# Combine weights from tanh in an adaLN block with top-two routing

**Trace summary.** One profiled execution on the slowest core, in us unless ns is written; L12 is line 12 of the kernel. 1 busy time (PEld: TensorE's weight loads), 2 busy tenths in 40 slices (PEclk: granted clock), 3 DMA queues, 4 the chain that ended last, 5 costly groups with the idle time before them and its releaser, 6 DMA issues.

```text
span 243.0 us, 3747 instructions; the slowest of 8 cores (237.2 to 243.0 us)
## 1 busy us (share of the span) xinstructions
PE 195.3 (80%) x1263; PEld 127.0 (52%) x1263; DVE 170.7 (70%) x373; ACT 108.6 (45%) x214; POOL 139.4 (57%) x224
## 2 busy tenths in 40 slices
PE   6697067999999786968727978898978939699994
PEld 6455013434589675924202333343434939599992
DVE  3274899999699863053955778778895576976990
ACT  2125400000120045153513878778689556555760
POOL 2132399595699992030043667678577354465992
PEclk9679655999999997597975999999999997979998
DMA  6200000000000000211680222012220500006001
GB/s 141 57 0 0 1 0 3 0 1 0 0 0 3 0 0 0 56 77 43 167 177 3 67 65 65 19 51 66 67 66 3 151 24 0 0 7 171 3 0 43
DMA packets 10162, 9.71 MB, mean 40 GB/s; under 512 B 1312, under 2 KB 8544, under 8 KB 10144
## 3 DMA queue, kind: packets, MB, share of 16 engines
q1 hardware_dynamic: 9856, 9.09, 14.0%
q10 hardware_dynamic: 288, 0.39, 0.6%
HBM read 8.02 MB, written 1.46 MB: 39 GB/s over the span
## 4 chain that ended last, share of the span: by engine, by line
DVE 36%; PE 33%; DMA 10%; POOL 8%; issue 5%; ACT 5%; SPq 1%; DVEq 0%; POOLq 0%; ACTq 0%
DVE negm L1135 8%; POOL act_lo L698 6%; DVE sh L1057 4%; DVE sprod L1055 4%; PE psum L1353 3%; DMA ks<-score_rows 3%; PE psum L1494 3%; DMA wmod_sb<-wmod 3%; PE psum L1313 3%; PE psum L1534 2%; DVE tb L1038 2%; DVE lm L1029 2%; DMA cb_first<-combine_rows 2%; PE psum L1563 2%; DVE tmp L1028 2%
## 5 line engine op out<-in xcount | busy, mean ns | idle before, releaser
L1135 DVE TENSOR_REDUCE negm<-psum 128x1 f32<-128x512 f32 x64 | 40.8, 685 | 14.7 <-PE psum L1494 13.2
L698 POOL TENSOR_TENSOR act_lo<-hid,act_hi 128x256 fp32r<-128x256 f32 x36 | 28.6, 818 | 16.4 <-ACT act_hi L892 16.3
L843 ACT ACTIVATE ex<-psum 128x1024 f32<-128x1024 f32 x32 | 31.8, 1020 | 8.1 <-PE psum L1519 7.8
L1494 PE MATMUL psum<-ks,qs 64*128 64x512 bf16 x64 | 22.7, 404 | 4.8 <-DMA ks<-score_rows 4.4
L1534 PE MATMUL psum<-ex,v_ext 128*32 128x256 f32 x256 | 21.3, 406 | 2.6 <-ACT ex L843 2.5
L1563 PE MATMUL psum<-h_hi,w_hi 128*128 128x256 f32 x72 | 21.7, 302 | 0.5 <-DVE hid L1237 0.4
L1237 DVE TENSOR_TENSOR hid<-psum,ex 128x256 f32<-128x256 f32 x36 | 15.0, 418 | 8.7 <-ACT ex L881 8.5
L1564 PE MATMUL psum<-h_hi,w_lo 128*128 128x256 f32 x72 | 21.0, 291 | 0.0
L1565 PE MATMUL psum<-h_lo,w_hi 128*128 128x256 f32 x72 | 21.0, 291 | 0.0
L892 ACT ACTIVATE act_hi<-hid 128x256 fp32r<-128x256 f32 x36 | 15.0, 416 | 13.1 <-DVE hid L1244 12.0
L1346 PE MATMUL psum<-amp,ident 128*128 128x512 f32 x16 | 11.7, 883 | 9.5 <-POOL amp L624 9.5
(11 more groups left out here) (258 smaller groups left out, 459.7 us busy)
## 6 DMA issues: line engine op xcount, KB each, us to landing
w_raw<-w_experts SPq DMA_DIRECT2D x9, 384.0 KB, 3.3
cb_first<-combine_rows SPq DMA_DIRECT2D x8, 128.0 KB, 3.3
ex<-combine_rows SPq DMA_DIRECT2D x8, 128.0 KB, 3.3
score_rows<-parts SPq DMA_DIRECT2D x2, 288.0 KB, 2.9
qs<-score_rows SPq DMA_DIRECT2D x2, 288.0 KB, 5.7
ks<-score_rows SPq DMA_DIRECT2D x2, 288.0 KB, 7.2
wmod_sb<-wmod ACTq DMA_DIRECT2D x1, 384.0 KB, 6.7
score_rows<-parts SPq DMA_DIRECT2D x2, 192.0 KB, 2.4
```

Source lines behind the costliest of these rows:

```text
L698: pool.tensor_tensor(act_lo[:, u % NA, :], hid[:, u % NH, :], act_hi[:, u % NA, :], ALU.subtract).then_inc(s_alo, 1)
L843: act.activation(ex[:, n % NX], psum[:, 3 + 2 * (n % 2):5 + 2 * (n % 2), :], ACT.Exp, scale=SCALE).then_inc(s_ex, 1)
L1135: dve.tensor_reduce(negm[:, w % 2, i // 2, i % 2:i % 2 + 1], ring_bank(u), AX, ALU.max, negate=True).then_inc(s_rel_dve, 1)
L1494: pe.matmul(dst, qs[head(g), p, tt * P:(tt + 1) * P], ks[head(g), p, :], start=True, stop=True, tile_position=(64 * g, 0)).then_inc(s_ring, 1)
```

**Timings so far.**

| | before |
|---|---|
| time, median of 3 | 245.37 us (244.4 to 246.79) |
| profiled execution | 244.72 us, its slowest core's span 243.0 us |
| spans of the 8 cores | 237.2 to 243.0 us |
| TensorE busy | 195.3 us (80%) |
| VectorE busy | 170.7 us (70%) |
| GpSimd busy | 139.4 us (57%) |
| ScalarE busy | 108.6 us (45%) |
| first matmul of the experts (core 2) | 185.94 us |
| chain that ended last | VectorE 36%, TensorE 33%, DMA 10%, GpSimd 8% |

**Reference program.**

```python
h2 = rmsnorm(X, norm2_w).reshape(B * S, d)
logits = h2 @ router_w
probs = jax.nn.softmax(logits, axis=-1)
topw, topi = jax.lax.top_k(probs, TOP_K)
topw = jax.nn.softmax(topw, axis=-1)
combine = jnp.sum(jax.nn.one_hot(topi, N_EXPERTS, dtype=h2.dtype) * topw[..., None], axis=1)
shared = swiglu(h2, sh_gate, sh_up, sh_down)
gate = jnp.einsum('td,edf->etf', h2, e_gate)
up = jnp.einsum('td,edf->etf', h2, e_up)
eout = jnp.einsum('etf,efd->etd', jax.nn.silu(gate) * up, e_down)
spec = jnp.einsum('etd,te->td', eout, combine)
return X + (shared + spec).reshape(B, S, d)
```

**Change tried.** All weights come from tanh in place of exp: with t = tanh(x/2), exp(x) is (1+t)/(1-t), and the two shares are 0.5 - 0.5 t and 0.5 + 0.5 t of the difference. The second largest logit goes into the same tanh instruction as the logits. The power on GpSimd for half 1 is gone, and both halves use ScalarE. `best_logit` takes in `find_first` and the search of the second largest, `find_second` prepares sum and difference of the two selections, and after the last tanh two VectorE instructions are left where there were six. `TAIL` has other places for nearly all steps, `LAG` is 9 and not 10, and the second value of `FIRST_WEIGHED` 6 and not 5. The constant `e_base` with its memset is left out as well.

```diff
@@ -61,10 +61,10 @@
     GP = 3
     GC = DH + 1
     NM = NE * NF
-    LAG = 10
+    LAG = 9
     NA = 8
     NGU = 4
-    FIRST_WEIGHED = (3, 5)
+    FIRST_WEIGHED = (3, 6)
     WPARTS = 2
 
     rows_dram = nc.dram_tensor("score_rows", [2, NP - PLACED, 2, DH, len(QPART), T], BF16, kind="Internal").ap()
...
@@ -295,6 +294,9 @@
         h2T = fb("h2T", [P, T])
         rt = fb("rt", [P, 5, TPH, E])
         r1 = fb("r1", [P, 8, TPH])
+        lg_less = fb("lg_less", [P, TPH * (E + 1)])
+        less, second = lg_less[:, 0:TPH * E].rearrange("p (t e) -> p t e", e=E), lg_less[:, TPH * E:]
+        th = fb("th", [P, 3, TPH * (E + 1)])
         comb = fb("comb", [P, TPH, E])
         combT = fb("combT", [TPH * E, P])
         h2_hi = fb("h2_hi", [P, T], F32R)
...
@@ -385,12 +387,11 @@
 
 
 
-        TAIL = (("context_rows", 1, 3), ("output_projection", 6, 4), ("residual", 6, 4), ("rms", 7, 6),
-                ("rms_root", 7, 6), ("rms_scale", 9, 7), ("h2_rows", 13, 8), ("h2_rest", 14, 10),
-                ("logits", 15, 10), ("best_logit", 15, 11), ("logits_exp", 15, 11), ("find_first", 17, 11),
-                ("find_second", 20, 11), ("difference", 22, 12), ("difference_exp", 23, 12),
-                ("block_residual", 24, 24), ("shares", 24, 13), ("combine", 25, 14),
-                ("combine_rows", 29, 17), ("combine_out", 30, 17))
+        TAIL = (("context_rows", 1, 4), ("output_projection", 3, 5), ("residual", 4, 5), ("rms", 5, 6),
+                ("rms_root", 5, 6), ("rms_scale", 7, 8), ("h2_rows", 9, 10), ("h2_rest", 10, 10),
+                ("logits", 11, 11), ("best_logit", 12, 11), ("logits_tanh", 12, 12), ("find_second", 14, 12),
+                ("difference", 16, 13), ("difference_tanh", 17, 14), ("block_residual", 20, 21),
+                ("combine", 19, 14), ("combine_rows", 21, 17), ("combine_out", 22, 17))
         LAST_SLOT = max(at for _, at, _ in TAIL)
         FIRST_TAIL = (NP + 2) * NU + 4
 
...
@@ -707,9 +707,6 @@
                 elif kind == "rms_root":
                     mine = slice(a * TPH, (a + 1) * TPH)
                     root(s_rms2, (a + 1) * TPH, sums[:, mine], 1, rstd_f[:, mine], s_rms2s)
-                elif kind == "difference_exp" and a == 1:
-                    pool.wait_ge(s_dd, 2)
-                    pool.tensor_tensor(r1[:, 5, :], e_base[:, 0:TPH], r1[:, 4, :], ALU.pow).then_inc(s_de, 1)
                 elif kind == "block_residual":
 
                     mine = slice(a * TPH, (a + 1) * TPH)
...
@@ -910,12 +907,12 @@
                     squares(a)
                 elif kind == "h2_rows":
                     h2_rows_out(a)
-                elif kind == "logits_exp":
+                elif kind == "logits_tanh":
                     act.wait_ge(s_lgm, a + 1)
-                    act.activation(rt[:, 1], rt[:, 0], ACT.Exp).then_inc(s_lge, 1)
-                elif kind == "difference_exp" and a == 0:
-                    act.wait_ge(s_dd, 1)
-                    act.activation(r1[:, 5, :], r1[:, 4, :], ACT.Exp).then_inc(s_de, 1)
+                    act.activation(th[:, 0], lg_less[:, :], ACT.Tanh, scale=0.5).then_inc(s_lge, 1)
+                elif kind == "difference_tanh":
+                    act.wait_ge(s_dd, a + 1)
+                    act.activation(r1[:, 5, :], r1[:, 4, :], ACT.Tanh, scale=0.5).then_inc(s_de, 1)
                 elif kind == "silu":
                     silu(a)
                 elif kind == "hidden":
...
@@ -1170,52 +1167,46 @@
             def wide(i):
                 return r1[:, i, :].unsqueeze(2).broadcast_to([P, TPH, E])
 
+            def first_of(pick):
+                link(dve.tensor_reduce(r1[:, 1, :], pick, AX, ALU.max))
+                link(dve.tensor_tensor(pick, pick, wide(1), ALU.is_equal))
+
             def best_logit(h):
                 u = ("logits", h, 0)
                 dve.wait_ge(s_ring, place_of[u] + 1)
                 lg = ring_bank(u)[:, 0:TPH * E].rearrange("p (t e) -> p t e", t=TPH)
                 link(dve.tensor_reduce(r1[:, 1, :], lg, AX, ALU.max))
-                link(dve.tensor_tensor(rt[:, 0], lg, wide(1), ALU.subtract))
+                link(dve.tensor_tensor(less, lg, wide(1), ALU.subtract))
                 dve.sem_inc(s_rel_dve, 1)
+                link(dve.scalar_tensor_tensor(rt[:, 2], less, 0.0, rank[:, :, :], ALU.is_ge, ALU.mult))
+                first_of(rt[:, 2])
+                link(dve.scalar_tensor_tensor(rt[:, 3], rt[:, 2], -3e38, less, ALU.mult, ALU.add))
+                link(dve.tensor_reduce(second, rt[:, 3], AX, ALU.max))
                 dve.sem_inc(s_lgm, 1)
 
-
-            def first_of(pick):
-                link(dve.tensor_reduce(r1[:, 1, :], pick, AX, ALU.max))
-                link(dve.tensor_tensor(pick, pick, wide(1), ALU.is_equal))
-
-            def find_first():
-                link(dve.scalar_tensor_tensor(rt[:, 2], rt[:, 0], 0.0, rank[:, :, :], ALU.is_ge, ALU.mult))
-                first_of(rt[:, 2])
-
             def find_second():
-
-                link(dve.scalar_tensor_tensor(rt[:, 3], rt[:, 2], -3e38, rt[:, 0], ALU.mult, ALU.add))
-                link(dve.tensor_reduce(r1[:, 3, :], rt[:, 3], AX, ALU.max))
-                link(dve.tensor_tensor(rt[:, 4], rt[:, 3], wide(3), ALU.is_equal))
+                link(dve.tensor_tensor(rt[:, 4], rt[:, 3], second.unsqueeze(2).broadcast_to([P, TPH, E]), ALU.is_equal))
                 link(dve.tensor_tensor(rt[:, 4], rt[:, 4], rank[:, :, :], ALU.mult))
                 first_of(rt[:, 4])
+                link(dve.tensor_tensor(rt[:, 0], rt[:, 2], rt[:, 4], ALU.add))
+                link(dve.tensor_tensor(rt[:, 1], rt[:, 4], rt[:, 2], ALU.subtract))
+                link(dve.tensor_scalar(rt[:, 0], rt[:, 0], 0.5, None, ALU.mult))
 
             def difference(h):
 
                 dve.wait_ge(s_lge, h + 1)
-                link(dve.tensor_reduce(r1[:, 2, :], rt[:, 1], AX, ALU.add))
+                link(dve.tensor_scalar(th[:, 1], th[:, 0], -1.0, 1.0, ALU.mult, ALU.add))
+                link(dve.reciprocal(th[:, 1], th[:, 1]))
+                link(dve.scalar_tensor_tensor(th[:, 2], th[:, 0], 1.0, th[:, 1], ALU.add, ALU.mult))
+                link(dve.tensor_reduce(r1[:, 2, :], th[:, 2, 0:TPH * E].rearrange("p (t e) -> p t e", e=E), AX, ALU.add))
                 link(dve.reciprocal(r1[:, 2, :], r1[:, 2, :]))
-                link(dve.tensor_tensor(rt[:, 1], rt[:, 1], rt[:, 4], ALU.mult))
-                link(dve.tensor_reduce(r1[:, 4, :], rt[:, 1], AX, ALU.add))
-                link(dve.scalar_tensor_tensor(r1[:, 4, :], r1[:, 4, :], 1.0, r1[:, 2, :], ALU.subtract, ALU.mult))
+                link(dve.scalar_tensor_tensor(r1[:, 4, :], th[:, 2, TPH * E:], 1.0, r1[:, 2, :], ALU.subtract, ALU.mult))
                 dve.sem_inc(s_dd, 1)
 
-            def shares(h):
+            def combine(h):
                 dve.wait_ge(s_de, h + 1)
-                link(dve.tensor_scalar(r1[:, 6, :], r1[:, 5, :], 1.0, None, ALU.add))
-                link(dve.reciprocal(r1[:, 6, :], r1[:, 6, :]))
-                link(dve.tensor_tensor(r1[:, 7, :], r1[:, 5, :], r1[:, 6, :], ALU.mult))
-
-            def combine():
-                link(dve.tensor_tensor(rt[:, 2], rt[:, 2], wide(6), ALU.mult))
-                link(dve.tensor_tensor(rt[:, 4], rt[:, 4], wide(7), ALU.mult))
-                link(dve.tensor_tensor(comb[:, :, :], rt[:, 2], rt[:, 4], ALU.add))
+                link(dve.scalar_tensor_tensor(rt[:, 1], rt[:, 1], 0.5, wide(5), ALU.mult, ALU.mult))
+                link(dve.tensor_tensor(comb[:, :, :], rt[:, 0], rt[:, 1], ALU.add))
                 dve.sem_inc(s_cm, 1)
 
             def combine_out(h):
...
@@ -1264,16 +1255,12 @@
                     h2_rest(a)
                 elif kind == "best_logit":
                     best_logit(a)
-                elif kind == "find_first":
-                    find_first()
                 elif kind == "find_second":
                     find_second()
                 elif kind == "difference":
                     difference(a)
-                elif kind == "shares":
-                    shares(a)
                 elif kind == "combine":
-                    combine()
+                    combine(a)
                 elif kind == "combine_out":
                     combine_out(a)
                 elif kind == "silu":
```

More of the change, by code:

```diff
@@ L93, in adaln_block @@
         minus_half = sb("minus_half", [P, NT])
-        e_base = sb("e_base", [P, NT])
         st6 = sb("st6", [P, NT, 6])
@@ L574, in _ @@
             pool.memset(minus_half[:, :], -0.5).then_inc(s_const, 1)
-            pool.memset(e_base[:, :], 2.718281828459045).then_inc(s_const, 1)
             for e in range(E):
                 pool.memset(rank[:, :, e:e + 1], float(E - e)).then_inc(s_const, 1)
-            pool.wait_ge(s_const, 4 + E)
+            pool.wait_ge(s_const, 3 + E)
             def root(s_from, value, src, small, dst, s_to):
```

**Forecast.** TensorE was taken to bound the expert stage, losing time to waits for tail steps. Gains of 2.8 + 1.6 + 2.0 less 1.5 give 4.9 us, with the shorter lag 5.4: 240.0 us, range 236.5 to 243.3 us.

**After the run.** The kernel now needs 2.8% more time.

The changed kernel takes 249.75 us (median of 4 runs, 249.67 to 251.8) where the kernel before takes 245.69 us in the same runs (244.4 to 246.79). The ratio is 1.028, with a 95% interval of 1.022 to 1.034: slower by 2.8%. The ratio is of undisturbed runs alone, so the changed kernel's 251.8 us is left out of it. It is not the quotient of the two medians, which is 1.017; the two profiled executions give 1.021. So the sign is clear, and the size lies at 2 to 3%.

What follows compares the result with a forecast made beforehand.

Steps and rivals of the forecast that it cites:

- the price of moving half 0's steps into the attention windows: Attention windows: some 17 routing instructions of half 0 cost about 3.4 us on VectorE, 1.5 us of it on the path.
- the residual of half 1: GpSimd in the expert stage: moved ahead of its unbroken 12.69 us run, so GpSimd won't become the bound at the end.
- the half clock in the expert stage: TensorE after its waits for half 1: clock 0.50 loses 2.4 us in all, of which about 2 come back.
- The stop for half 1's rows: TensorE in the expert stage, waiting 3.83 us for half 1's scaled rows: about 1 us left, 2.8 us gained.
- The second stop: TensorE in the expert stage, waiting for half 1's combine weights: from 2.11 to about 0.5 us, 1.6 us gained.
- the shorter `LAG`: Lag cut from 10 to 9: a little gain, taking the summed gain from 4.9 to 5.4 us.
- The 1.87 us wait: VectorE's wait for half 0's combine weights in the expert stage: goes, with weights ready about two attention windows earlier.
- The rival: Tanh in neither exp's nor silu's table: eight 1.28 us loads, not two; near 249 us; no separate chance given.

**Why the prediction was wrong.**

The main cause is where the tail steps of half 0 went. With tanh, the shorter chain behind it and all of half 1's new places kept, and only half 0's places put back, the kernel took 241.62 us beside 246.07 us of the kernel before, a ratio of 0.988; with half 0's new places it takes 249.75 us, a ratio of 1.028 (1.017 by the medians). The attention windows grew from 66.2 to 75.9 us (mean of the cores) and the expert stage shrank from 57.0 to 52.4 us.

The forecast was 240.0 us. The time lies outside the range of 236.5 to 243.3 us, and on the other side of no change.

**The failed step: the price of moving half 0's steps into the attention windows, "that costs about 3.4 us on VectorE, of which I count 1.5 on the path".** The attention windows lost 9.7 us. Three things were missed, and a fourth added to them.

1. The root on GpSimd. Half 0's root moved from behind the split of a window's row maxima to ahead of it. The step list is taken in order by every engine, so GpSimd waited 2.06 us for ScalarE's squares and TensorE 1.66 us for GpSimd. The prediction looked at GpSimd only for the residual of half 1. Moving nothing but this root, with the steps from the projection on that feed it, in the kernel before made it 2.4 us longer in attention and the whole 1.013 times as long (1.003 to 1.024); moving it back in the changed kernel, with the scaling and the rows behind it, won 2.6 to 3.1 us of attention.
2. The other early places of half 0. With the root put back, attention is still at 72.9 us, 4.8 us above the 68.1 us of the kernel with all of half 0's places put back. The routing instructions lie in it, which take 6.7 us on VectorE where 3.4 us were counted on top of 1.0 us that stood there: all 22 stood in front of the last row maximum, and single ones of 0.17 us were stretched to 0.64, 0.73 and 1.01 us beside GpSimd's instructions. The prediction left 1.9 of the 3.4 us off the path, since half 0's last weights had held the start of the experts before; TensorE's stop for these weights just ahead of the experts had been 0.4 us on every core. Putting the routing behind the last scores won 2.2 to 2.6 us, though it then held up ScalarE at the end of attention. How the 4.8 us divide between routing, scaled rows, half 0's residual on GpSimd and the clock (low for 16.0 us there, for 5.6 us with all places put back) was not separated.
3. The last 1.9 us: with all of half 0's places put back attention is at 68.1 us and not at 66.2 us. There best_logit holds seven instructions where two and then three stood apart. ScalarE's first tanh waits for all of them, and TensorE stops for 1.6 us for the exponentials behind it, where it had stopped for 0.5 us; the clock then was at 0.50 for 3.4 to 10.2 us. How the 1.9 us divide between this stop, a later one at half 0's last tanh and the clock was not separated.
4. The clock. The prediction priced the half clock in the expert stage and had no term for it in attention, where it had been at 1.00. In the changed kernel it was at 0.50 there for 10 to 30 us. On core 5 TensorE stopped for 1.67, 1.01 and 1.36 us within three windows before it fell; on six other cores it fell during the first stop, of 1.66 us, or within 1.1 us of its end. With matmuls put into most of TensorE's waits two cores kept the full clock and took 72.5 us where the slowest cores had taken 77.4 us, so by this estimate about 5 of the 11.2 us of a slow core go with the clock.

**Expert stage: 2.8 + 1.6 + 2.0 = 6.4 us forecast, 4.6 us measured.** The stop for half 1's rows went from 3.83 to 0.7 us, 3.1 us gained for 2.8 us forecast: right. The second stop was to shrink from 2.11 to 0.5 us and is 1.8 us long; the shorter end of the chain is there, but VectorE gets to it no sooner, since its 22 instructions are as many as before and the middle ones stand one unit later. That term was mis-sized by 1.3 us. Of the two stretches at half clock behind these stops, counted at 1.2 us each, of which 2.0 us were to come back, one is gone on most cores, the one behind the second stop is not: about 1.2 us by the prediction's own price. What the shorter `LAG` gave was not separated.

**The early weights of half 0.** The 1.87 us wait went, as said. It was worth little: in the kernel with half 0's old places VectorE waits 1.4 us for these weights and the experts take 52.9 us in place of 52.4 us. The prediction named that wait as part of the first stop of TensorE; without the early weights, with two units more for half 1's rows, that stop is 0.6 to 1.9 us by core.

**Tables.** The rival was tanh outside of the tables of exp and silu, which was to end at 249 us. The time is close to that by coincidence; the mechanism isn't there. No load stands at either tanh, in attention or between the silus, and loads fell from seven to five (ScalarE, core 7):

```profile
178.57 0.22 ACT L912 ACTIVATE th<-lg_less 128x18 f32<-128x18 f32 x1 [3.83 <-DVEq L1185]
178.69 1.01 ACT L840 ACTIVATE ex<-psum 128x1024 f32<-128x1024 f32 x1
...
209.91 0.39 ACT L878 ACTIVATE ex<-psum 128x256 f32<-128x256 f32 x1 [0.17 <-PE psum L1552]
211.54 0.22 ACT L912 ACTIVATE th<-lg_less 128x18 f32<-128x18 f32 x1 [1.24 <-DVEq L1185]
```

The Trainium skill, on its page "ScalarE: Activation LUTs" in the section on table sets, puts tanh into the set of exp; the first two rows agree. For the set in use between the silus, the last two rows are the evidence.

**Range and chance.** 240.0 us is near the changed kernel without half 0's new places (241.62 us), not the changed kernel. Its chance of being slower, 0.07, left out that steps were moved into a stage bound by VectorE with a chain through GpSimd and TensorE in every window.

**What to carry to other kernels.**

When a list of steps sets the order of several in-order engines, a step that is moved must be followed on each engine that takes part in it, also on the one with little to do: ask what stands right behind it there, and who waits for that. A few small instructions between the ones that free another engine's buffers cost their whole length in that engine's time, so put them where their engine is idle for another reason. And before work is moved earlier, price what its early arrival is worth in the stage that uses it; here it was half a microsecond.

**What the runs showed of the hardware.**

A stop of TensorE can cost far more than its length, by the clock, and how much depends on what follows it. With only the root moved in the kernel before, the stop of 1.67 us left the clock of attention at 1.00 on four cores and at 0.95 on four, where it was low for 3.4 us. In the changed kernel, where the early routing follows the same stop, the clock was at 0.50 for 10 to 30 us. These are the stops on core 5, where it fell behind the third; the longer time of the last row's matmuls shows it:

```profile
162.89 0.27 PE L1487 MATMUL psum<-ident_bf,mpad 128*128 128x128 bf16 x2 [1.67 <-POOL mpad L679]
...
170.40 0.39 PE L1481 MATMUL psum<-ks,qs 64*128 64x512 bf16 x1 [1.01 <-DVEq L1180]
...
173.26 0.60 PE L1481 MATMUL psum<-ks,qs 64*128 64x512 bf16 x1 [1.36 <-DVE negm L1132]
```

On core 7 it fell behind the first stop and stayed down for 27 us, in which TensorE was busy for 2.3 to 3.0 of each 3 us, at half speed, and no stop was longer than 0.53 us. What held it down so long is not shown.

A tiny VectorE instruction can take as long as the GpSimd instruction beside it. At 177.26 us one of 128x16 elements took 1.01 us next to a GpSimd subtraction of 0.99 us that began 0.01 us earlier; the same instruction in half 1, with GpSimd idle, took 0.17 us:

```profile
177.25 0.99 POOL L693 TENSOR_TENSOR w_lo<-w_raw,w_hi 128x384 fp32r<-128x384 f32 x1
177.26 1.01 DVE L1183 SCALAR_TENSOR_TENSOR rt<-rt,lg_less 128x16 f32<-128x16 f32 x1
...
180.05 0.67 POOL L687 TENSOR_TENSOR qs<-mrows,qs 128x256 bf16<-128x256 bf16 x1 [1.81 <-ACT mrows L833]
...
180.11 0.64 DVE L1189 TENSOR_TENSOR rt<-rt,rank 128x16 f32<-128x16 f32 x1
...
186.49 0.72 POOL L714 TENSOR_TENSOR t<-x,rows 128x256 f32<-128x256 f32 x1
186.52 0.73 DVE L1208 SCALAR_TENSOR_TENSOR rt<-rt,r 128x16 f32<-128x16 f32 x1
...
211.07 0.17 DVE L1183 SCALAR_TENSOR_TENSOR rt<-rt,lg_less 128x16 f32<-128x16 f32 x1
```

In each pair VectorE ends when GpSimd does. The Trainium skill, on its page "SBUF — State Buffer" in the section "SBUF: two separate sides", says that the two engines share a port pair under an exclusive lock: a VectorE instruction with two SBUF inputs and a GpSimd instruction that reads SBUF don't run together, and the later one waits for the whole of the other. These rows agree, with 0.47 to 0.84 us of waiting for instructions of 0.17 us.
